# Rows turned back by TensorE and copied by ScalarE, and a ring of ten result tiles, in a transformer layer with routed experts

**Trace summary.** The page is one execution under the profiler, slowest core; times in us unless marked ns, Lnnn a source line. Parts: engine busy times, 40 slices in busy tenths (PEclk is TensorE's granted clock), DMA queues, the critical chain, the costliest instruction groups (busy, mean ns, idle before and its releaser), DMA issues. The chain is left out here.

```text
span 651.3 us, 14373 instructions
## 1 busy us (share of the span) xinstructions
PE 583.0 (90%) x4292; PEld 516.9 (79%) x4292; DVE 438.9 (67%) x1730; ACT 329.9 (51%) x1056; POOL 378.4 (58%) x589
## 2 busy tenths in 40 slices
PE   2469999999999999999996776798998999999976
PEld 2349999899999999999974465696987999999962
DVE  3736888788888888888873979987442454454426
ACT  2545666666666666566641634763443444444420
POOL 1535666665656666665643748888887455545520
PEclk9999999999999999999996857898999999999989
DMA  9079910000000000000000001163454777777347
GB/s 195 1 300 412 411 45 1 2 0 0 0 0 0 0 0 0 0 0 0 2 2 2 1 13 38 47 220 91 132 154 126 218 244 227 226 239 226 118 182 226
DMA packets 39796, 66.76 MB, mean 103 GB/s; under 512 B 7522, under 2 KB 26724, under 8 KB 39748
## 3 DMA queue, kind: packets, MB, share of 16 engines
q1 hardware_dynamic: 31076, 54.84, 26.5%
q0 software_dynamic: 4544, 9.45, 4.0%
q10 hardware_dynamic: 4128, 1.91, 1.3%
HBM read 36.25 MB, written 29.92 MB: 102 GB/s over the span
## 5 line engine op out<-in xcount | busy, mean ns | idle before, releaser
L1965 POOL DMA_INDIRECT ys<-yo,dst x78 | 75.0, 961 | 62.4 <-DVE yo L1853 48.6
L1556 ACT ACTIVATE hid<-bank,slab 128x256 f32<-128x256 f32 x156 | 64.2, 471 | 87.0 <-PE bank L1420 87.0
L1434 PEld LDWEIGHTS bank<-slab,hid 128*128 128x128 f32 x624 | 75.6, 192 | 4.0 <-DVE yb L1841 2.1
L1957 POOL DMA_INDIRECT xs<-hrow,slot_i x64 | 63.1, 985 | 25.2 <-issue 24.6
L1434 PE MATMUL bank<-slab,hid 128*128 128x128 f32 x624 | 76.2, 275 | 1.3 <-DVE yb L1841 1.3
L1420 PE MATMUL bank<-hg,slab 128*128 128x256 f32 x312 | 76.3, 389 | 0.2 <-DVE hg L1815 0.2
L1420 PEld LDWEIGHTS bank<-hg,slab 128*128 128x128 f32 x312 | 58.1, 196 | 7.4 <-issue 0.6
L1822 DVE SCALAR_TENSOR_TENSOR row<-xt,etab 128x2 f32<-128x2 f32 x39 | 10.9, 279 | 52.9 <-DMA ys<-yo,dst 52.9
L408 PE MATMUL bank<-aH,W2p 128*128 128x128 f32 x192 | 42.4, 303 | 0.1
L985 POOL TENSOR_TENSOR nL<-aL,ones 128x128 f32<-128x128 bf16 x32 | 16.9, 528 | 42.6 <-ACT aL L694 42.6
L408 PE MATMUL bank<-kv,W1b 128*128 128x128 f32 x192 | 41.4, 298 | 0.0
(11 more groups left out here) (338 smaller groups left out, 1904.6 us busy)
## 6 DMA issues: line engine op xcount, KB each, us to landing
slab<-in_slabs_dram SPq DMA_DIRECT2D x39, 578.0 KB, 4.0
xs<-fill SPq DMA_DIRECT2D x34, 528.0 KB
xt<-xs SPq DMA_DIRECT2D x39, 132.0 KB
yg<-ys SPq DMA_DIRECT2D x8, 512.0 KB, 6.6
xr<-in_L_attn_x_dram SPq DMA_DIRECT2D x16, 128.0 KB, 6.9
ys<-yo,dst POOLq DMA_INDIRECT x78
xs<-hrow,slot_i POOLq DMA_INDIRECT x64, 2.3
out_dram<-xr SPq DMA_DIRECT2D x16, 64.0 KB, 1.8
```

What stands on the lines that cost most here:

```text
L1434: mm = pe.matmul(y[:, s * D:(s + 1) * D], hid[i % 2][:, n, s * P:(s + 1) * P], right, start=(n == 0), stop=(n == FT - 1), skip_group_check ...
L1556: nc.scalar.activation(hid[i % 2][:, n, :], e_half(i, n), ACT.Gelu_apprx_tanh, bias=bias).then_inc(e_x, 1)
L1957: pool.indirect_dma_start(out=xs[:, :], out_offset=bass.IndirectOffsetOnAxis(ap=slot_i[:, i, c:c + 1], axis=0), in_=hrow[:, c, :], in_offs ...
L1965: pool.indirect_dma_start(out=ys[:, :], out_offset=bass.IndirectOffsetOnAxis(ap=dst[r][:, s:s + 1], axis=0), in_=yo[r][:, s, :], in_offset ...
```

**Old kernel.**

| what | value |
|---|---|
| time, median of 3 runs | 653.15 us (652.16 to 654.03) |
| the profiled execution's own time | 653.06 us |
| its span in the profile | 651.3 us |
| TensorE (PE) matmuls busy | 583.0 us (90%) |
| VectorE (DVE) busy | 438.9 us (67%) |
| ScalarE (ACT) busy | 329.9 us (51%) |
| GpSimd (POOL) busy | 378.4 us (58%) |
| GpSimd scatters, x78 | 75.0 us, 961 ns each |
| GpSimd dispatches, x64 | 63.1 us, 985 ns each |

**Computes.**

```
h = layernorm(x) * (1 + cb) + sb                  # the rows that are routed
probs = softmax(h @ w_router.T)                   # 8 experts
vals, idx = top_k(probs, 2)
gates = sum(one_hot(idx, 8) * vals)
acc = gelu(h @ Ws1.T + bs1) @ Ws2.T + bs2         # shared expert, every token
y[e] = gelu(h @ W1[e].T + b1[e]) @ W2[e].T + b2[e]
x = x + gb * SCALE * (acc + sum_e y[e] * gates[e])
```

**Change tried.** GpSimd's `scale` and `shift` go. Once `hT` holds the finished rows of a group, TensorE transposes them back into the same PSUM bank (`turn_back`), and ScalarE copies the bank into `hrow` (`rows_of`). `turn` of the group two later now waits for that copy. GpSimd's list gets nine `pause` operations, each of which zeroes a tile of 128x1024 that nothing reads. The ring of the result tiles, with its gates and destinations, goes from 4 to 10, the scatters of the first four tiles come behind the last dispatch, and the scatter of tile j waits for the result of tile j + 6 at first, falling by one every three tiles to tile j itself from tile 21 on. Core of the diff (sizes of tables and buffers left out):

```diff
+RY = 10
-YS_ROWS = 2 * B * S + RX * TS
+YS_ROWS = 2 * B * S + RY * TS
...
                 def turn(g):
                     pe.wait_ge(xn_ready, g + 1)
                     if g >= 2:
-                        pe.wait_ge(hT_ready, g - 1)
+                        pe.wait_ge(placed, g - 1)
...
+                def turn_back(g):
+                    pe.wait_ge(hT_ready, g + 1)
+                    for j in range(GRP):
+                        t = pe.transpose(bank[4 + g % 2][:, j * P:(j + 1) * P], hT[:, g * GRP + j, :], ident[:, :])
+                    t.then_inc(backed, 1)
...
                 route(0)
+                turn_back(0)
+                turn_back(1)
                 result(4)
...
                 route(1)
+                turn_back(2)
+                turn_back(3)
                 result(6)
...
                 route(2)
+                turn_back(4)
+                turn_back(5)
                 down(2)
...
                 route(3)
+                turn_back(6)
+                turn_back(7)
                 down(5)
...
+                def rows_of(g):
+                    act.wait_ge(backed, g + 1)
+                    nc.scalar.copy(hrow[:, g * GRP:(g + 1) * GRP, 0:D], bank[4 + g % 2][:, :].rearrange("p (c d) -> p c d", c=GRP)).then_inc(placed, 1)
...
                 to_exp()
+                rows_of(0)
+                rows_of(1)
                 normalise(2)
...
                 modulate(3)
+                rows_of(2)
+                rows_of(3)
                 exps(1)
...
                 gelu(2)
+                rows_of(4)
+                rows_of(5)
                 to_exp()
...
                 gelu(5)
+                rows_of(6)
+                rows_of(7)
                 to_exp()
...
-                    r = j % RX
-                    if j >= RX:
-                        dve.wait_ge(s_sc[r], 16 * SUB * (j // RX))
+                    r, v = j % RX, j % RY
+                    if j >= RY:
+                        dve.wait_ge(s_sc[v], 16 * SUB * (j // RY))
...
-                def scale(g):
...
-                def shift(g):
...
+                def pause(n):
+                    if n:
+                        pool.wait_ge(pause_done, n)
+                    nc.gpsimd.memset(rested[:, :], 0.0).then_inc(pause_done, 1)
...
-                def scatter(j):
-                    r = j % RX
+                def scatter(j, behind=0):
+                    v = j % RY
                     pool.wait_ge(meta_ready, j + 1)
                     for s in range(SUB):
-                        pool.wait_ge(e_yo, SUB * j + s + 1)
+                        pool.wait_ge(e_yo, SUB * min(j + behind, N_TILES - 1) + s + 1)
```

More of the change, by code:

```diff
@@ L49 @@
 RX = 4
+RY = 10
 RW = 5
-YS_ROWS = 2 * B * S + RX * TS
+YS_ROWS = 2 * B * S + RY * TS
 ROW = D + 4
-N_TAB = E + E + E * E + CAP // TS + N_TILES + CH + 8 + D
+N_TAB = E + E + E * E + CAP // TS + N_TILES + CH + SUB * RY + D
 def program(nc, x, w_q, w_kv, w1, b1, w2, b2, w_router,
@@ L127, in program @@
         at = 0
-        for name, width in (("iota", E), ("down", E), ("tri", E * E), ("step", CAP // TS), ("tile", N_TILES), ("tau", CH), ("dump", 8), ("b2row", D)):
+        for name, width in (("iota", E), ("down", E), ("tri", E * E), ("step", CAP // TS), ("tile", N_TILES), ("tau", CH), ("dump", SUB * RY), ("b2row", D)):
             cut[name] = tabs[:, at:at + width]
@@ L1221, in program @@
             yb = [psb(f"yb{i}", [P, SUB, D]) for i in range(2)]
-            yo = [psb(f"yo{i}", [P, SUB, D]) for i in range(RX)]
+            yo = [psb(f"yo{i}", [P, SUB, D]) for i in range(RY)]
             ysum = [psb(f"ysum{i}", [P, GRP, D]) for i in range(2)]
-            row2 = psb("row2", [P, SUB])
+            row2, rested = psb("row2", [P, SUB]), psb("rested", [P, 1024])
+            pause_done = sem("pause_done")
             ecol = psb("ecol", [P, LONGEST])
-            gt = [psb(f"gt{i}", [P, SUB]) for i in range(RX)]
-            dst = [psb(f"dst{i}", [P, SUB], I32) for i in range(RX)]
+            gt = [psb(f"gt{i}", [P, SUB]) for i in range(RY)]
+            dst = [psb(f"dst{i}", [P, SUB], I32) for i in range(RY)]
             wz_ready, wz_copied = sem("wz_ready"), sem("wz_copied")
@@ L1232, in program @@
             eps_ready, ecol_ready = sem("eps_ready"), sem("ecol_ready")
-            ln_step, rs_step, r_ready, xn_ready, scaled, placed = (sem(n) for n in ("ln_step", "rs_step", "r_ready", "xn_ready", "scaled", "placed"))
+            ln_step, rs_step, r_ready, xn_ready, backed, placed = (sem(n) for n in ("ln_step", "rs_step", "r_ready", "xn_ready", "backed", "placed"))
             turned, hT_ready, lg_ready = sem("turned"), sem("hT_ready"), sem("lg_ready")
@@ L1240, in program @@
             s_half = [sem(f"s_half{i}") for i in range(2)]
-            s_xt, s_sc = ([sem(f"{n}{i}") for i in range(RX)] for n in ("s_xt", "s_sc"))
+            s_xt, s_sc = [sem(f"s_xt{i}") for i in range(RX)], [sem(f"s_sc{i}") for i in range(RY)]
             s_yg = [sem(f"s_yg{i}") for i in range(NG)]
@@ L1262, in all_scattered @@
             def all_scattered(eng):
-                for r in range(RX):
-                    eng.wait_ge(s_sc[r], 16 * SUB * len(range(r, N_TILES, RX)))
+                for r in range(RY):
+                    eng.wait_ge(s_sc[r], 16 * SUB * len(range(r, N_TILES, RY)))
             def load(eng, g):
@@ L1517, in normalise @@
                         act.wait_ge(turned, PARTS[k - 1][0])
-                        act.wait_ge(scaled, PARTS[k - 1][0])
                     for j in range(GRP):
@@ L1823, in meta @@
                                              op0=ALU.not_equal, op1=ALU.add)
-                    dve.scalar_tensor_tensor(out=gt[r][:, :], in0=xt[r][:, :, D + 1], scalar=e, in1=xt[r][:, :, D + 3],
+                    dve.scalar_tensor_tensor(out=gt[v][:, :], in0=xt[r][:, :, D + 1], scalar=e, in1=xt[r][:, :, D + 3],
                                              op0=ALU.not_equal, op1=ALU.mult).then_inc(meta_step, 1)
                     dve.wait_ge(meta_step, j + 1)
-                    dve.tensor_tensor(dst[r][:, :], row2[:, :], cut["dump"][:, SUB * r:SUB * (r + 1)], ALU.min)
-                    dve.tensor_tensor(gt[r][:, :], xt[r][:, :, D + 2], gt[r][:, :], ALU.add).then_inc(meta_ready, 1)
+                    dve.tensor_tensor(dst[v][:, :], row2[:, :], cut["dump"][:, SUB * v:SUB * (v + 1)], ALU.min)
+                    dve.tensor_tensor(gt[v][:, :], xt[r][:, :, D + 2], gt[v][:, :], ALU.add).then_inc(meta_ready, 1)
                     dve.wait_ge(meta_ready, j + 1)
@@ L1852, in e_post @@
                         for s in range(SUB):
-                            dve.tensor_scalar(yo[r][:, s, :], yb[i % 2][:, s, :], gt[r][:, s:s + 1], None, ALU.mult).then_inc(e_yo, 1)
+                            dve.tensor_scalar(yo[v][:, s, :], yb[i % 2][:, s, :], gt[v][:, s:s + 1], None, ALU.mult).then_inc(e_yo, 1)
                 dve.tensor_scalar(diag[:, :], ident[:, :], b2c[:, 0:1], None, ALU.mult).then_inc(d_ready, 1)
@@ L1930, in add_bias @@
                     pool.tensor_tensor(xg, xg, gab[:, :].unsqueeze(1).broadcast_to([P, GRP, D]), ALU.add).then_inc(xg_ready, 1)
-                def scale(g):
-                    pool.wait_ge(xn_ready, g + 1)
-                    pool.tensor_tensor(hrow[:, g * GRP:(g + 1) * GRP, 0:D], xn[:, part(g) % 2, (g - PARTS[part(g)][0]) * GRP:(g - PARTS[part(g)][0] + 1) * GRP, :],
-                                       cbrow[:, :].unsqueeze(1).broadcast_to([P, GRP, D]), ALU.mult).then_inc(scaled, 1)
-                def shift(g):
-                    pool.wait_ge(scaled, g + 1)
-                    hx = hrow[:, g * GRP:(g + 1) * GRP, 0:D]
-                    pool.tensor_tensor(hx, hx, sbrow[:, :].unsqueeze(1).broadcast_to([P, GRP, D]), ALU.add).then_inc(placed, 1)
+                def pause(n):
+                    if n:
+                        pool.wait_ge(pause_done, n)
+                    nc.gpsimd.memset(rested[:, :], 0.0).then_inc(pause_done, 1)
                 def add_shared_bias(g):
@@ L1958, in dispatch @@
                                                     in_=hrow[:, c, :], in_offset=None).then_inc(s_half[k // 2], 16)
-                def scatter(j):
-                    r = j % RX
+                def scatter(j, behind=0):
+                    v = j % RY
                     pool.wait_ge(meta_ready, j + 1)
                     for s in range(SUB):
-                        pool.wait_ge(e_yo, SUB * j + s + 1)
-                        pool.indirect_dma_start(out=ys[:, :], out_offset=bass.IndirectOffsetOnAxis(ap=dst[r][:, s:s + 1], axis=0),
-                                                in_=yo[r][:, s, :], in_offset=None).then_inc(s_sc[r], 16)
+                        pool.wait_ge(e_yo, SUB * min(j + behind, N_TILES - 1) + s + 1)
+                        pool.indirect_dma_start(out=ys[:, :], out_offset=bass.IndirectOffsetOnAxis(ap=dst[v][:, s:s + 1], axis=0),
```

(42 more changed lines are left out.)

**Forecast.** VectorE was taken as the busiest engine in routing, TensorE as full in the loop. 5 to 8 us less 2 to 3 plus 1 to 3 made about 5.5 us off 653.15: 647.5 us, range 641 to 653.

**Outcome.** Change in run time: -2.5%.

The kernel takes 636.66 us in the median of 9 runs (632.70 to 641.15), against 653.28 us in the median of 10 runs of the kernel before: 16.6 us less. The ratio is 0.9754 with a 95% interval of 0.9722 to 0.9787. The profiled execution took 636.74 us, with a span of 635.0 us.

What follows compares the result with a forecast made beforehand.

Steps and rivals of the forecast that it cites:

- the waits that show: Expert loop, TensorE already full: ring and earlier dispatch end can return only waits for late rows, 1.7 us, and results, 1.3.
- Ten meetings of a VectorE step with a GpSimd tensor operation: Routing stage: about ten meetings of about 1.5 us vanish, 15 us of VectorE time, 5 to 8 us on the path.
- The added transposes and copies: Routing stage: 32 transposes, partly where TensorE is full, and eight ScalarE copies ahead of normalisation take back 2 to 3 us.
- The other side: Routing stage: pauses hold VectorE like shifts, turn back and copy delay normalisation; nothing won, near 655.5 us; slower given 0.10.
- The end: After the last tile of the expert loop: the chain stays as it was; no gain or loss was put on it.

**Why the prediction was wrong.**

It forecast 5.5 us less, and 16.6 us went (653.28 to 636.66 us). The main cause is GpSimd in two roles. Its tensor operations (multiplications and additions over 128x512) held up VectorE's steps in the routing stage: with 16 of them gone, the expert loop starts 10.9 us earlier in the profiled executions (449.72 to 438.79 us). With 16 unused ones put back into the changed kernel it took 646.10 us, with 16 writes of like length in the same places 640.10 us. And GpSimd's list, which it works off in order, brought out the last rows for the loop 19.0 us earlier (the last dispatch begins at 478.10 instead of 497.11 us), so that the loop, ready earlier, does not have to stand and wait for them. By the profiled executions, 10.9 us came at the loop's start, where 2 to 6 us net were forecast, and 6.5 us between there and the tenth tile, where 1 to 3 us were forecast; 1.1 us were lost behind it.

**The loop was said to return at most the waits that show, 1.7 us for rows and 1.3 us for results.** This step failed. The new order of the list with its ring, dispatches ahead of scatters, put into the kernel before with nothing else, took it to 645.37 us: 7.4 us less by the medians, 6.3 us by the ratio, where 1 to 3 us were forecast. A wait that shows is what is left after everything ahead of it has been slow too. In the kernel before, the tenth tile of the loop, the first that needs the last two parts of the tokens, got its rows 5.6 us after the last dispatch began, at 502.73 us. TensorE stood ready only 1.7 us earlier, because it had lost time ahead: the loop started late, its first two tiles ran at a granted clock of 0.65, and VectorE, which waited for scatters stuck between the dispatches, brought results late. Shorten one of these, and another wait grows. With a ring of ten result tiles but the scatters left in place, the waits for scatters went, the wait for rows grew to 6.4 us, and the kernel took 653.64 us, no less than before. With 32 transposes added to the kernel before and nothing else, the loop of the profiled execution started 3.7 us earlier, VectorE then stood up to 7.7 us for a scatter, and the tenth tile was fed within 0.3 us of the old time; the kernel took 653.37 us.

The prediction had both facts in hand: it named the 12 tensor operations and the eight scatters that leave the list ahead of the last dispatch. It then capped their worth by the waits in sight. Those did come back: from its start to the tenth tile the loop is 6.5 us shorter, 3.6 us where the waits of 3.0 us had been and 2.9 us in the first two tiles, which now run at a clock of 1.00. What the cap left out is that the earlier rows also decide how much of an earlier start of the loop counts.

**Ten meetings of a VectorE step with a GpSimd tensor operation were to vanish, 15 us, of which a third to a half lies on the path.** The mechanism was right, and the 5 to 8 us were too small. Held steps ahead of the loop (at least 0.4 us longer than their like) fell from 14 to 7, and their excess from 21.4 to 9.3 us, and the loop's start moved by 10.9 us. With the 16 unused tensor operations there were 14 held steps with 22.0 us again, and the loop started at 449.05 us. How much of the 10.9 us is VectorE's time itself stays open, since TensorE's clock went with it: its mean from 366 us to the loop's start was 0.81 before and 0.91 after. Two kernels that had 0.87 there started the loop at 445.98 us (the kernel before with 32 transposes added) and at 443.22 us (the changed kernel with the old ring, whose GpSimd list is the same in this stage).

**The added transposes and copies were to take back 2 to 3 us.** No such cost showed: with the 32 transposes alone the kernel before kept its time, 653.37 us, and its loop started no later (445.98 us); the copies were not tried alone. Eight transposes take 1.07 us at full clock and a copy 0.59 us, and both engines had idle time: at 390 to 410 us of the changed kernel TensorE was busy for 15.85 and ScalarE for 13.66 of 20 us. TensorE's clock at 420 to 430 us is 1.00 with the change and 0.72 without. The transposes alone do not make it so: it was 0.78 with them in place and the 16 unused tensor operations put back, and 0.98 at 420 to 432 us in one kernel without any. The loop's start moved from 445.9 to 452.6 us among five kernels with 16 more tensor operations.

**The other side was that the pauses, which only write, hold VectorE as the shifts did.** They do not, with exceptions. With each of the 16 operations replaced by a write of like length the loop started at 439.16 us. Two-input steps ran through such writes at their usual time; only one-input casts and scalar steps, and what came behind them, were held, to 0.8 to 1.4 us.

**The end was to keep its chain.** It did: from the tenth tile's feed to the end it is 148.6 us before and 149.7 us after.

Taken alone, the turn back with the old ring gives 9.8 us (643.57 us against 653.37) and the ring with the new order 7.4 us; together 16.6 us.

**What to carry to other kernels.**

Where a stage can start only when two chains are done, a short wait on one of them is not its slack but the difference of the two: work out when each would be ready without the other, and expect a change to one chain to pay only down to the other. An engine that issues transfers in order is such a chain, so count what stands in its list ahead of the last transfer that somebody needs. And when VectorE sets the pace, look in its timeline for steps that take a multiple of their like, and at what GpSimd runs beside them.

**What the runs showed of the hardware.**

In 10 of the 14 meetings of the kernel before that held VectorE, its step is listed as starting ahead of GpSimd's operation, and still it is the one that is held to the end of it: one starts at 390.59 us against 391.04 us, and they end at 392.41 and 392.31 us. By the Trainium skill, SBUF — State Buffer, "Who interferes with whom", whichever of the two issues first gets the ports; the starts in these profiles do not show that order.

The time of the changed kernel mostly goes with the granted clock from run to run: 632.70 us at a mean of 0.984, 641.15 us at 0.969, but 640.97 us at 0.974. That is a spread of 8.5 us, where the kernel before spread over 3.5 us.

GpSimd needs 1.27 us of its list for each indirect DMA, 0.96 us and 0.30 us until the next, whether it is a dispatch or a scatter. That is as much as a tensor operation of 128x512 takes (1.27 us).
